# Gated delta rule on one core: the block being solved in PSUM, sums of logs on GpSimd, and a new order of norms, gates and table loads

## The diff under test

On VectorE each block's open rows are first copied from SBUF (`arena`) into PSUM; the scaling of a row reads PSUM and writes SBUF, the updates and decays of the rows still open read and write PSUM, and the slots' weights are copied into PSUM once per pair. The sums of logs move from VectorE to the end of `logs` on GpSimd. ScalarE's table of Ln and Exp is named only where the set changes; norms stand earlier, and the gates of pair 0 and the scored copies and decays of the later pairs stand later. GpSimd takes the gates of pair 1 at rows 14 and 7 instead of 20 and 14, and the keys of the next pair at row 3 of every pair but the last.

```diff
@@ -76,8 +76,8 @@
 
 def phases():
 
-    yield from ((("values", 0), len(FIRST)), (("scores", 0), 24), (("scores", 1), 24), (("scores", 2, 0), 12), (("gates", 0), 8),
-                (("scores", 2), 12))
+    yield from ((("values", 0), len(FIRST)), (("scores", 0), 24), (("scores", 1), 24), (("scores", 2, 0), 12), (("scores", 2), 12),
+                (("gates", 0), 8))
     for c in range(1, NC):
         if c == 2:
             yield ("scores", 3), 12
...
             def norms(c):

-                log_and_exp()
...
             def scored(c, part):

-                log_and_exp()
...
             def decays(c, part):

-                log_and_exp()
...
             def core(c, r):

-                log_and_exp()
...
@@ -862,17 +858,21 @@
 
             first_values()
             scores(0)
+            log_and_exp()
             decays3(0)
             norms(0)
             decays(0, 1)
             scored(0, 1)
             scored(0, 0)
             scores(1)
+            log_and_exp()
             decays(0, 0)
             scores(2, 0)
-            gates(0)
+            log_and_exp()
             norms(1)
             scores(2, 1)
+            gates(0)
+            log_and_exp()
             scored(1, 1)
             decays3(1)
             decays(1, 1)
@@ -880,28 +880,23 @@
             for c in range(1, NC):
                 if c == 2:
                     scores(3, 1)
+                    log_and_exp()
                 core(c - 1, 0)
                 decays(c, 0)
                 core(c - 1, 1)
+                if c + 1 < NC:
+                    norms(c + 1)
                 if c == 1:
-                    norms(2)
                     scores(3, 0)
-                    log_and_exp()
                 residual(c - 1)
-                if c == 1:
-                    scored(2, 1)
-                    decays3(2)
-                    decays(2, 1)
                 values(c)
                 gates(c)
-                if c == 2:
-                    norms(3)
-                    scored(3, 1)
-                    decays3(3)
-                    decays(3, 1)
+                log_and_exp()
                 if c + 1 < NC:
+                    scored(c + 1, 1)
+                    decays3(c + 1)
+                    decays(c + 1, 1)
                     scored(c + 1, 0)
-            log_and_exp()
             last_squares(0)
             act.wait_ge(gated, 2 * NC - 2)
             last_inverse(0)
...
@@ -960,7 +955,16 @@
                                grid(gg, H * TP, 2 * c * TP + a, (TP, 2), (1, n), (0, w)), ALU.mult)
                         last = tt(ar(ST0 + STEP_AT[b], (STEP_AT[-1], 2), (w, n - 1), (1, w)), ar(M0 + MASK_AT[b] + w, (0, 2), (w, n - 1), (1, w)),
                                   grid(gg, H * TP, 2 * c * TP + a + 1, (TP, 2), (1, n - 1), (0, w)), ALU.mult)
-                last.then_inc(logs_made, 1)
+                link(last)
+                for k in range(1, 4):
+                    for b, (a, n) in enumerate(BLOCKS):
+                        if a and (b < UPPER) == bool(part):
+                            w = 2 * (ROWS - a)
+                            x = [ar(PA0 + PAST_AT[b] + i * w, (PAST_AT[-1], 2), (1, w)) for i in (k - 1, k)]
+                            last = tt(x[1], x[1], x[0], ALU.add)
+                    if k < 3:
+                        link(last)
+                last.then_inc(sums_made, 1)
 
             def logs3(c):
 
@@ -1005,14 +1009,14 @@
                     link(tt(below, below, ar(D30[c % 2] + 8 * r, (0, r), (1, 8)), ALU.mult))
                     if c and r == 28:
                         logs(c, 0)
-                    if c and r == 20:
+                    if c and r == (20, 14, 20)[c - 1]:
                         gate(c - 1, 0)
-                    if c and r == 14:
+                    if c and r == (14, 7, 14)[c - 1]:
                         gate(c - 1, 1)
-                    if c + 1 < NC and r == 9:
+                    if c + 1 < NC and r == (9, 9, 5)[c]:
                         logs(c + 1, 1)
                         logs3(c + 1)
-                    if c == 1 and r == 5:
+                    if c + 1 < NC and r == 3:
                         keys(c + 1)
 
             def weighed(c):
...
@@ -1314,7 +1316,6 @@
                     dve.wait_ge(turned, 2)
                 ts(nin[:, 0], ar(KQS0 + 1, (2048, 2), (65, T)), 1e-6, None, ALU.add).then_inc(nin_done, 1)
                 if c == 0:
-                    sums(0, 1)
                     turn_scores(1)
                     dve.wait_ge(turned, 4)
                 ts(nin[:, 1], ar(KQS0 + 32, (2048, 2), (64, T)), 1e-6, 64.0, ALU.add, ALU.mult).then_inc(nin_done, 1)
...
 
-            def sums(c, part):
-
-                dve.wait_ge(logs_made, 2 * c + 2 - part)
-                for k in range(1, 4):
-                    for b, (a, n) in enumerate(BLOCKS):
-                        if a and (b < UPPER) == bool(part):
-                            w = 2 * (ROWS - a)
-                            x = [ar(PA0 + PAST_AT[b] + i * w, (PAST_AT[-1], 2), (1, w)) for i in (k - 1, k)]
-                            last = tt(x[1], x[1], x[0], ALU.add)
-                    if k < 3:
-                        link(last)
-                last.then_inc(sums_made, 1)
-
             def solve(c):
 
                 def after(hh):
@@ -1377,6 +1365,7 @@
                 dve.wait_ge(kk_made, 2 * c + 2)
                 dve.wait_ge(coef_done, 3 * c + 3)
                 dve.wait_ge(decays_made, 4 * c + 2)
+                link(nc.vector.tensor_copy(ps(2 * S + 384, (1, 4 * T)), weigh[:, c % 2].rearrange("p h x -> p (h x)")))
                 for b, (a, n) in enumerate(BLOCKS):
                     w = 2 * (ROWS - a)
                     if b == UPPER:
@@ -1388,42 +1377,51 @@
                     def key(hh, r, *dims):
                         return ar(KK0[c % 2] + 992 * hh + 32 * r, *dims)
 
+                    def now(hh, s, m=None):
+                        at = 3 * S + 192 * hh if a else (3 - hh) * S
+                        return ps(at + (s - a) * w, *([] if m is None else [(w, m)]), (1, w))
+
+                    for hh in range(2):
+                        after(hh)
+                        if hh and not a:
+                            dve.wait_ge(head_step[0], steps_to(c, 6))
+                        done(hh, nc.vector.tensor_copy(now(hh, a, n), col(hh, a, n)))
                     for r in range(a + n - 1, a - 1, -1):
                         mask = ar(M0 + MASK_AT[b] + (r - a) * w, (1, w))
                         for hh in range(2):
                             after(hh)
-                            done(hh, stt(col(hh, r), col(hh, r), bk[:, c % 2, hh, r:r + 1], mask, ALU.mult, ALU.mult))
+                            done(hh, stt(col(hh, r), now(hh, r), bk[:, c % 2, hh, r:r + 1], mask, ALU.mult, ALU.mult))
                         for s in range(r - 1, a - 1, -1):
                             for hh in range(2):
                                 if s == r - 1:
                                     after(hh)
                                 k0 = KK0[c % 2] + 992 * hh + 32 * r + s
-                                done(hh, stt(col(hh, s), col(hh, r), arena[:, k0:k0 + 1], col(hh, s), ALU.mult, ALU.add))
+                                done(hh, stt(now(hh, s), col(hh, r), arena[:, k0:k0 + 1], now(hh, s), ALU.mult, ALU.add))
                         if r > a:
                             for hh in range(2):
                                 after(hh)
-                                x = col(hh, a, r - a)
+                                x = now(hh, a, r - a)
                                 done(hh, tt(x, x, ar(ST0 + STEP_AT[-1] * hh + STEP_AT[b] + (r - a - 1) * w, (0, r - a), (1, w)), ALU.mult))
                     if a:
-                        past = [ps(2 * S + 240 * hh, (w, n), (1, w)) for hh in range(2)]
+                        past = [ps(2 * S + 192 * hh, (w, n), (1, w)) for hh in range(2)]
                         for hh in range(2):
                             after(hh)
                             done(hh, tt(past[hh], col(hh, a, n), ar(PA0 + PAST_AT[-1] * hh + PAST_AT[b], (w, n), (1, w)), ALU.mult))
                         for hh in range(2):
-                            done(hh, nc.vector.tensor_copy(ps(2 * S + 240 * hh + n * w, (1, w)),
+                            done(hh, nc.vector.tensor_copy(ps(3 * S + 384 + 48 * hh, (1, w)),
                                                            ar(PA0 + PAST_AT[-1] * hh + PAST_AT[b] + (n - 1) * w, (1, w))))
                     else:
                         for hh in range(2):
                             after(hh)
                     for hh in range(2):
                         done(hh, tt(ps(S * hh, (w, n), (1, w)), col(hh, a, n),
-                                    grid(weigh, 8 * T, 4 * T * (c % 2) + 2 * T * hh + 2 * a, (0, n), (1, w)), ALU.mult))
+                                    ps(2 * S + 384 + 2 * T * hh + 2 * a, (0, n), (1, w)), ALU.mult))
                     if a:
```

(24 more changed lines are left out.)

## The program it belongs to

```python
scores = softmax(h @ Wgate)                  # 4 experts, the best 2 are kept per token
q, k = l2norm(silu(h @ Wq)), l2norm(silu(h @ Wk))      # 8 heads of 64
v, beta = silu(h @ Wv), sigmoid(h @ Wb)
g = -exp(A_log) * softplus(h @ Wa + dt_bias)
def step(S, x):                              # S: 4 experts x 8 heads x 64 x 64, 31 tokens in order
    S = S * exp(gt)                          # a token acts on its own two experts only
    delta = (vt - kt @ S) * bt
    S = S + outer(kt, delta)
    return S, (qt * scale) @ S
core = sum over experts of w_full * o
core = core * rsqrt(mean(core * core) + 1e-5) * o_norm_weight * silu(h @ Wg)
h = h + core @ Wo
```

## Where the time went without the edit

| what | value |
| --- | --- |
| median of three executions | 711.79 us (706.24 to 711.93) |
| profiled execution | 708.61 us, span 707.0 us |
| VectorE busy over the span | 604.2 us (85%) |
| ScalarE, GpSimd, TensorE busy | 320.3, 337.3, 420.5 us |
| from 190 to 660 us (470 us), busy: VectorE, GpSimd, ScalarE, TensorE | 457.8, 281.7, 205.6, 256.8 us |
| VectorE line 1406 (decay products of the open rows), 176 instructions | 51.0 us |
| VectorE lines 1437 and 1441 (products with the rows above), 192 each | 86.2 and 84.8 us |
| table loads of ScalarE | 30, 38.5 us |

### Profiler output for the unedited kernel

The page is one execution under the profiler, slowest core; times in us unless marked ns, Lnnn a source line. Parts: engine busy times, 40 slices in busy tenths (PEclk is TensorE's granted clock), DMA queues, the critical chain, the costliest instruction groups (busy, mean ns, idle before and its releaser), DMA issues. The chain is left out here.

```text
span 707.0 us, 14805 instructions
## 1 busy us (share of the span) xinstructions
PE 420.5 (59%) x5688; PEld 302.1 (43%) x5688; DVE 604.2 (85%) x1888; ACT 320.3 (45%) x552; POOL 337.3 (48%) x655
## 2 busy tenths in 40 slices
PE   5894864984698515265990097634960642980357
PEld 3772653752375204231780056312830411850327
DVE  5977575395999999999999999999939999999533
ACT  5143426965856336196430175650373650270160
POOL 2551013003987244798718355289826899700000
PEclk9898585997798856567795588655995655995577
DMA  9200000000029001600100001600000000000003
GB/s 202 91 1 2 0 1 0 1 4 1 21 96 173 15 0 62 108 15 0 62 1 0 0 1 63 122 1 1 0 1 0 3 2 0 1 0 0 3 1 116
DMA packets 35414, 20.72 MB, mean 29 GB/s; under 512 B 25616, under 2 KB 31120, under 8 KB 35216
## 3 DMA queue, kind: packets, MB, share of 16 engines
q1 hardware_dynamic: 35344, 19.78, 11.6%
HBM read 11.45 MB, written 8.32 MB: 28 GB/s over the span
## 5 line engine op out<-in xcount | busy, mean ns | idle before, releaser
L1401 DVE SCALAR_TENSOR_TENSOR arena<-arena 128x58 f32<-128x58 f32 (+6 forms) x368 | 119.7, 384 | 0.0
L518 PE MATMUL psum<-hnT,keep 128*128 128x512 f32 x128 | 67.3, 674 | 53.1 <-ACT kqs L750 50.1
L1437 DVE TENSOR_TENSOR psum<-psum,arena 128x200 f32<-128x200 f32 (+5 forms) x192 | 86.2, 492 | 0.0
L1441 DVE TENSOR_TENSOR arena<-arena,psum 128x200 f32<-128x200 f32 (+5 forms) x192 | 84.8, 481 | 0.0
L1395 DVE SCALAR_TENSOR_TENSOR arena<-arena,bk 128x58 f32<-128x58 f32 (+6 forms) x232 | 68.2, 333 | 4.3 <-ACT arena L799 4.3
L615 PEld LDWEIGHTS psum<-keep,gbuf 128*128 128x128 f32 x248 | 58.5, 311 | 17.6 <-issue 9.0
L518 PEld LDWEIGHTS psum<-hnT,keep 128*128 128x128 f32 x128 | 26.4, 217 | 88.0 <-ACT kqs L750 56.6
L1005 POOL TENSOR_TENSOR arena<-arena 128x240 f32<-128x240 f32 (+14 forms) x120 | 55.4, 462 | 9.4
L1004 POOL TENSOR_TENSOR arena<-arena 128x240 f32<-128x240 f32 (+14 forms) x120 | 55.4, 461 | 9.4
L615 PE MATMUL psum<-keep,gbuf 128*128 128x128 f32 x248 | 56.3, 381 | 5.1 <-DVE gbuf L1480 5.1
L571 PE MATMUL psum<-arena,vbuf 32*64 32x32 f32 x1536 | 22.3, 262 | 62.2 <-DVE arena L1460 42.9
(11 more groups left out here) (226 smaller groups left out, 1048.4 us busy)
## 6 DMA issues: line engine op xcount, KB each, us to landing
scratch<-s SPq DMA_DIRECT2D x24, 256.0 KB, 2.8
arena<-scratch SPq DMA_DIRECT2D x24, 256.0 KB, 5.7
arena<-in_xT_dram SPq DMA_DIRECT2D x3, 672.0 KB
out_dram<-h SPq DMA_DIRECT2D x7, 256.0 KB, 2.0
keep<-in_late_dram SPq DMA_DIRECT2D x1, 1453.5 KB, 6.7
arena<-in_early_dram SPq DMA_DIRECT2D x1, 896.0 KB, 5.0
arena<-in_xT_dram SPq DMA_DIRECT2D x1, 588.0 KB
out_dram<-h SPq DMA_DIRECT2D x1, 192.0 KB, 1.9
```

What stands on the lines that cost most here:

```text
L518: mm(psum[:, o, :], wproj[1 - w][:, c * 128:(c + 1) * 128], hnT[:, b:b + 4].rearrange("p b j t -> p (b j t)"), start=True, stop=True).then ...
L1401: done(hh, stt(col(hh, s), col(hh, r), arena[:, k0:k0 + 1], col(hh, s), ALU.mult, ALU.add))
L1437: done(hh, tt(ps(S * hh, (w, a), (1, w)), ps(2 * S + 240 * hh + k * w, (0, a), (1, w)), key(hh, a + k, (1, a), (0, w)), ALU.mult))
L1441: done(hh, tt(col(hh, 0, a), col(hh, 0, a), ps(S * hh, (w, a), (1, w)), ALU.add))
```

## A guess before measuring

The prediction took VectorE to bound the stretch from 190 to 660 us. Its terms took net 96 us off VectorE, to about 616 us; giving back some 20 us gave 636 us, range 612 to 668.

## Measured

Change in run time: -12.3%.

The changed kernel takes 623.55 us (median of four runs, 619.8 to 625.08) where the kernel before takes 711.52 us; the ratio is 0.8771, with a 95% interval of 0.8712 to 0.8829. The profiled spans are 618.2 and 707.0 us.

A forecast was written before the change was run, and what follows sets the result against it.

The forecast's parts named there:

- The main cause: VectorE's small operations, both tensors in SBUF: slow only beside GpSimd, 0.88 us each against about 0.18; rows in PSUM should escape.
- multiply-adds: VectorE's 368 row updates in the solve: about 69 us instead of 119.7, with group tails, 51 us off.
- scalings: VectorE's 232 row scalings in the solve: from 68.2 to about 48 us, 20 off.
- decay products: VectorE's products of line 1406 before the change: from 51.0 to about 38 us, 13 off.
- The sums: Sums of logs leave VectorE for GpSimd: 21 us off VectorE.
- The copies into PSUM: VectorE's 56 copies into PSUM and four of weights, at 0.1 to 0.35 us each: 12 us added.
- The products with weights: VectorE's products with the slots' weights: a saving of perhaps 3 us.
- What was given back: Some 20 us returned: GpSimd needs some 85 to 95 us per pair, and VectorE may stall between pairs.
- the reason named: Between pairs: ScalarE's score copies for the next pair stand behind values and gates, so VectorE may stall; no separate size.
- Fewer table loads: ScalarE's table loads: fewer of them, lying mostly off the path; no size given.
- The way to the other side: Just-written PSUM reads cost 776 small operations 0.1 us more each, stalls between pairs reach 40: about 730 us; slower 0.03.

## Review

### Why the prediction was right, and where its terms were off

**The main cause.** VectorE's small operations with both tensors in SBUF waited for GpSimd's operations; with one tensor in PSUM they don't. The forecast rested on this (0.18 us per multiply-add with GpSimd at rest against 0.88 us beside its gate products) and it held. With rows in SBUF the 368 multiply-adds take 119.7 us, and 73.4 us once GpSimd's row products and most of its gate products are left out; in PSUM they take 67.8 and 66.8 us, and 66.6 to 66.7 in three more kernels with GpSimd at work. The old kernel without that work of GpSimd takes 622.28 us, the changed kernel with all of it 623.55. With the rows alone put back into SBUF the changed kernel takes 671.26 us, so they bring 48 of the 88 us. The other 40 belong to the sums of logs, the order and the table loads together; by adding up, 25.2 us are less work of VectorE and 15.2 us are waits that went, but no run parts them in a kernel with the rows in SBUF. The Trainium skill states the rule, in "SBUF — State Buffer", section "Who interferes with whom": an instruction of VectorE with two SBUF inputs contends with a GpSimd instruction that reads SBUF, one with at most one SBUF input, outside the modes that use two ports, does not, and who comes second is blocked until the other is done. The traces agree: the longest multiply-add in SBUF took 1310 ns, about one gate product of GpSimd (1267 ns), the longest in PSUM 317 ns.

**The sizes.** The forecast took 51, 20 and 13 us off the multiply-adds, scalings and decay products; measured were 51.9, 20.6 and 15.6. The sums left with 20.9, as forecast. The copies into PSUM cost 15.4 us instead of 12. Altogether VectorE's busy time fell by 97.8 us where 96 was forecast. That the total fits so well is in part luck. The forecast added up the times of groups of instructions, and measured in that way its terms and the one that it left out come to 89.3 us. The busy time counts once the ends by which successive instructions overlap, and that overlap grew: the groups add up to 58.8 us more than the busy time before and to 68.4 us more after.

**A term that was left out.** The products with weights, which got a PSUM operand, saved 2.5 us where the forecast had perhaps 3. The products with decays had no term at all. They read two SBUF tensors as before and grew from 13.9 to 20.7 us, the longest from 782 to 1427 ns; with GpSimd's work left out they take 12.6 us. Where the open rows lie decides it: with the rows put back into SBUF they take 14.7 us, and in the three other kernels with rows in PSUM and GpSimd at work 21.1 to 22.9. GpSimd's share of the stretch of the solves does not: it is 71% (316.8 of 449 us) at 14.7 us and 73% (291.3 of 400 us), with the sums back on VectorE, at 21.1. A reading that fits, and was not tried: with rows in SBUF the scaling just before has waited for GpSimd already, and with rows in PSUM the product with decays is the first that must wait. So some 7 of the 88 us saved on the three lines come back there.

**The place of the sums.** The forecast counted the 21 us as taken off the end and GpSimd's load as part of what is given back. With the sums back on VectorE the changed kernel takes 623.68 us against 623.55, no difference: VectorE works 19.5 us more, GpSimd 18.5 less, and the wait before the last solve shrinks from 17.15 to 4.57 us. Here the transfer only moved the wait. That the 21 us come off the end as long as VectorE alone bounds the kernel, as the forecast had it, was not tried.

**What was given back.** The forecast gave back 20 us to GpSimd's chain and to ScalarE's copies standing behind values and gates; that is the step whose size was off, and most of the 12.4 us between 636 and 623.55: VectorE's idle time grew by 9.0 us and not by 20. The new waits did come, 17.15 us of them before the last solve and for the reason named, and some 4 us more between the last transpose and the end (52.6 us against 48.7). But the old order had idled for 4.34 us before the first solve and 10.85 us for the norms in the third, and the forecast did not count that these would go. Only 1.66 us stand ahead of the first solve now. The start of the first solve is no measure of the change, as it moved by 4.06 us between two kernels that are the same up to there. Fewer table loads (41 before, 19 after) the forecast put mostly off the path; no run tried them alone.

**The way to the other side.** A cost of 0.1 us for each read of PSUM just written did not show: six multiply-adds of 58 columns took 1.21 us in SBUF and 1.22 in PSUM, with GpSimd at rest.

**What the wait of 17 us was.** Ahead of the last solve VectorE stands for 17.15 us, and GpSimd, whose own solve of that pair needs the same decays, for 18.71. For VectorE it was not worth 17 us. With ScalarE's decays for that solve moved ahead of values and gates the wait fell to 2.1 us, but 11.5 us came back in the same solve for the score copies still behind, and the kernel took 615.63 us: GpSimd's solve, and the gates in the middle of it, came some 14 us earlier, and with them the values and gates that TensorE's last core needs. With the gates of pair 1 put back to GpSimd's rows 20 and 14 the wait fell to 6.36 us and the kernel took 616.85. Both gained some 7 to 8 us, by shortening the chain over GpSimd's gates, projection, values and gates, which in the changed kernel ends about as late as VectorE. How much more is to be had with both was not tried.

### What to carry to other kernels

Where VectorE and GpSimd work side by side, compare one form of instruction in stretches with GpSimd busy and at rest; a factor of several between them prices the wait. Beside a busy GpSimd, short-lived fp32 rows that are updated many times are worth a copy into PSUM: the copies cost 15 us here, and three lines of VectorE fell by 88 (238.9 to 150.8). With most of GpSimd's work left out the same lines gain 11.7 us and the copies still cost 15.1. An operation that keeps two SBUF inputs goes on waiting, and here it waited more (13.9 to 20.7 us). Once the bounding engine's work is 16% shorter, look for the chain that ends nearly as late before moving more work onto it.

### What was not expected

- GpSimd hardly gains from VectorE's absence: its gate products took 1267 ns each beside the SBUF rows and 1271 beside the PSUM rows, its row products 445 and 429 ns. In these kernels the wait lies on VectorE's side.
- With GpSimd at rest, PSUM and SBUF operands cost a small fp32 operation the same (1.22 and 1.21 us for six).
- A wait of VectorE taken away in front of a solve came back inside it: 17.15 us became 2.1 and 11.5 us. The kernel still gained 8 us, since GpSimd's wait of 18.71 us fell to 3.65 and it carried the longer chain.
